# An expert MLP with a rotation behind it: the Gelu rows in their PSUM banks, four slots for the fp16 halves

### What is the reference?

```
h = gelu(x @ Wi[e] + bi[e])              # 128x512 times 512x2048
o = h @ Wo[e] + bo[e]                    # 128x2048 times 2048x512
r = o + x
y = (r - mean(r)) * rsqrt(var(r) + 1e-12) * gamma[e] + beta[e]
out = rotation of y in pairs (0,1) and (2,3) of each four numbers, by theta and phi of the sequence
```

### What does the change do?

The step `z_bank` writes its result back into the PSUM bank that it read. Gelu works in place in that bank, the Copy to the high half and the low half's step read it there, and the SBUF tile `hid` goes (setup uses the space of `hT16`). `h16` has one slot for each of the four banks, so ACT waits for the transpose of the same bank of the sequence before. PE may write a bank again only after `lo_group` has read it: a new semaphore `s_free` is raised by an `engine_nop` of DVE behind each `lo_group`, and `first_product` waits for it in place of `s_z`.

```
--- before.py
+++ after.py
@@ -74,7 +74,6 @@
     Q = 4
     QN = H * I // P // Q
     XB = 6
-    HB = 2
     WO_SPLIT = 2
     assert T == P and S == P and H == BANK and E % 2 == 0 and NB == Q == KH
 
@@ -95,8 +94,7 @@
         staged = sb("staged", [P, 2, QN])
         bi_all = sb("bi_all", [P, 2, I])
         bgb_all = sb("bgb_all", [P, 2, 3, H])
-        hid = sb("hid", [P, I])
-        h16 = sb("h16", [P, HB, 2, BANK], F16)
+        h16 = sb("h16", [P, NB, 2, BANK], F16)
         hT16 = sb("hT16", [P, NB, 2, GC, P], F16)
         xbuf = sb("xbuf", [P, XB, H])
         x16 = sb("x16", [P, 2, H], F16)
@@ -129,6 +127,7 @@
         boot_ps = pb("boot_ps", [P, BANK])
 
 
+        hid = hT16[:].rearrange("p n a c t -> p (n a c t)").bitcast(F32)
         keys_i = hid[:, 0:129].bitcast(I32)
         iota_i = hid[:, 132:261].bitcast(I32)
         keys_e = hid[:, 264:393]
@@ -179,6 +178,7 @@
         s_xlo = sem("s_xlo")
         s_g1 = sem("s_g1")
         s_z = sem("s_z")
+        s_free = sem("s_free")
         s_gelu = sem("s_gelu")
         s_hT = [sem(f"s_hT{i}") for i in range(NB)]
         s_hhi = sem("s_hhi")
@@ -254,7 +254,7 @@
                 sp.wait_ge(s_hlo[n], 1)
                 sp.sem_clear(s_hlo[n])
                 sp.dma_start_transpose(hT16[:, n].rearrange("p a c t -> p (a c) t"),
-                                       h16[:, n % HB].rearrange("p a t -> p (a t)")).then_inc(s_hT[n], 16)
+                                       h16[:, n].rearrange("p a t -> p (a t)")).then_inc(s_hT[n], 16)
 
             def iteration(s, k, inner=False):
                 if there(s, -1, inner):
@@ -466,17 +466,15 @@
                 a.activation(x16[:, 0, :], x_of(s), ACT.Copy, scale=SX).then_inc(s_xhi, 1)
 
             def gelu_bank(s, k, n):
-                hb = hid[:, n * BANK:(n + 1) * BANK]
+                bank = z_ps[:, n, :]
                 act.wait_ge(s_z, s * NB + n + 1)
-                a.activation(hb, hb, ACT.Gelu).then_inc(s_gelu, 1)
+                a.activation(bank, bank, ACT.Gelu).then_inc(s_gelu, 1)
                 act.wait_ge(s_gelu, s * NB + n + 1)
 
 
-                if n >= HB:
-                    act.wait_ge(s_hT[n - HB], (s + 1) * 16)
-                elif not isinstance(s, int) or s >= 1:
-                    act.wait_ge(s_hT[n - HB + NB], s * 16)
-                a.activation(h16[:, n % HB, 0, :], hb, ACT.Copy, scale=HSCALE[k]).then_inc(s_hhi, 1)
+                if not isinstance(s, int) or s >= 1:
+                    act.wait_ge(s_hT[n], s * 16)
+                a.activation(h16[:, n, 0, :], bank, ACT.Copy, scale=HSCALE[k]).then_inc(s_hhi, 1)
 
             def store(s):
                 b = slot_value(act, BATCH, s, S - 1)
@@ -624,7 +622,7 @@
 
                 dve.wait_ge(s_g1, s * NB + n + 1)
                 hb = slice(n * BANK, (n + 1) * BANK)
-                v.scalar_tensor_tensor(out=hid[:, hb], in0=z_ps[:, n, :], scalar=ZS,
+                v.scalar_tensor_tensor(out=z_ps[:, n, :], in0=z_ps[:, n, :], scalar=ZS,
                                        in1=row(bi_all, b, hb), op0=ALU.mult, op1=ALU.add).then_inc(s_z, 1)
 
             def lo_x(s):
@@ -633,10 +631,10 @@
                                        op0=ALU.mult, op1=ALU.subtract).then_inc(s_xlo, 1)
 
             def lo_group(s, k, n):
-                hb = slice(n * BANK, (n + 1) * BANK)
                 dve.wait_ge(s_hhi, s * NB + n + 1)
-                v.scalar_tensor_tensor(out=h16[:, n % HB, 1, :], in0=hid[:, hb], scalar=HSCALE[k], in1=h16[:, n % HB, 0, :],
+                v.scalar_tensor_tensor(out=h16[:, n, 1, :], in0=z_ps[:, n, :], scalar=HSCALE[k], in1=h16[:, n, 0, :],
                                        op0=ALU.mult, op1=ALU.subtract).then_inc(s_hlo[n], 1)
+                v.engine_nop().then_inc(s_free, 1)
 
             os, mean, var, t, rstd = ln[:, 0:1], ln[:, 1:2], ln[:, 2:3], ln[:, 3:4], ln[:, 4:5]
 
@@ -818,7 +816,7 @@
                             last.then_inc(s_g1, 1)
 
             def first_product(s, j, n, b):
-                pe.wait_ge(s_z, (s - 1) * NB + n + 1)
+                pe.wait_ge(s_free, (s - 1) * NB + n + 1)
                 cs = slice(n * BANK, (n + 1) * BANK)
                 for k in range(KH):
                     for a, w in PASSES:
```

### Where does the old version spend its time?

One profiled execution on the slowest core, in us unless ns is written; L12 is line 12 of the kernel. 1 busy time (PEld: TensorE's weight loads), 2 busy tenths in 40 slices (PEclk: granted clock), 3 DMA queues, 4 the chain that ended last, 5 costly groups with the idle time before them and its releaser, 6 DMA issues.

```text
span 3021.5 us, 54615 instructions
## 1 busy us (share of the span) xinstructions
PE 2744.7 (91%) x12306; PEld 1220.8 (40%) x12307; DVE 2377.5 (79%) x5177; ACT 887.4 (29%) x1433; POOL 1603.3 (53%) x1619
## 2 busy tenths in 40 slices
PE   2888999889999989998999999999889989999998
PEld 1333444334444434433444444444334433444443
DVE  4688878877778887888877888878887788877777
ACT  4222332223332223322333222222223222233332
POOL 4879727973017974479700478706876479700000
PEclk9899999999999999999999999999999999999999
DMA  4546445655444655546544446545465546534343
GB/s 161 139 115 166 114 132 123 161 129 126 87 101 126 159 132 128 132 111 170 118 108 91 125 114 170 128 105 142 121 153 142 132 105 164 123 87 91 80 94 70
DMA packets 742560, 375.89 MB, mean 124 GB/s; under 512 B 682816, under 2 KB 682944, under 8 KB 733824
## 3 DMA queue, kind: packets, MB, share of 16 engines
q1 hardware_dynamic: 677568, 173.95, 29.9%
q0 software_dynamic: 25984, 130.29, 13.2%
q10 hardware_dynamic: 38976, 71.32, 7.3%
HBM read 174.13 MB, written 33.55 MB: 69 GB/s over the span
## 4 chain that ended last, share of the span: by engine, by line
PE 29%; DVE 29%; DMA 23%; issue 11%; DVEq 6%; ACTq 1%; POOL 1%; ACT 1%; SPq 0%; POOLq 0%
DMA xbuf<-in_x 16%; PE z_ps L825 15%; PE o_ps L841 14%; DVE h L638 7%; DMA hT<-h 5%; DVEq L195 3%; DVE xbuf L671 2%; DVE hid L627 2%; DVE x L632 2%; DVE ln L665 2%; DVE ln L667 2%; DVE xbuf L654 1%; DVE y L686 1%; DVE turned L683 1%; DMA xT<-x 1%
## 5 line engine op out<-in xcount | busy, mean ns | idle before, releaser
L825 PE MATMUL z_ps<-wi,xT 128*128 x6096 | 1449.0, 389 | 173.3 <-DMA xT<-x 119.5
L841 PE MATMUL o_ps<-wo,hT 128*128 x6144 | 1423.8, 382 | 47.7 <-DMA hT<-h 35.0
L825 PEld LDWEIGHTS z_ps<-wi,xT 128*128 128x128 f16 x6096 | 607.8, 100 | 945.7 <-issue 287.9
L841 PEld LDWEIGHTS o_ps<-wo,hT 128*128 128x128 f16 x6144 | 605.0, 98 | 791.0 <-issue 86.2
L471 ACT ACTIVATE hid<-hid 128x512 f32<-128x512 f32 x512 | 322.0, 629 | 1507.4 <-DVE hid L627 1506.2
L638 DVE SCALAR_TENSOR_TENSOR h<-hid,tok,h 128x512 f16<-128x512 f32 x512 | 494.4, 966 | 43.5 <-ACT h L479 31.0
L405 POOL TENSOR_TENSOR wi<-staged 128x512 f32<-128x512 f32 x112 | 133.8, 1195 | 650.1 <-DVE xbuf L648 639.1
L479 ACT ACTIVATE h<-hid,tok 128x512 f16<-128x512 f32 x512 | 369.6, 722 | 281.1 <-DMA hT<-h 262.0
L627 DVE SCALAR_TENSOR_TENSOR hid<-z_ps,tok,bi_all 128x512 f32<-128x512 f32 x512 | 382.2, 747 | 80.1 <-DVE y L686 28.1
L338 POOL TENSOR_SCALAR staged<-staged,wscale 128x512 f32<-128x512 f32 x224 | 197.7, 883 | 20.9
L646 DVE TENSOR_SCALAR ln<-inv,ex 128x1 f32 (+1 forms) x128 | 27.3, 214 | 211.5 <-issue 173.8
(11 more groups left out here) (124 smaller groups left out, 1771.3 us busy)
## 6 DMA issues: line engine op xcount, KB each, us to landing
staged<-in_L_cond_Wi POOLq DMA_DIRECT2D x56, 1024.0 KB, 5.7
staged<-in_L_cond_Wo POOLq DMA_DIRECT2D x56, 1024.0 KB, 6.1
xbuf<-in_x ACTq DMA_DIRECT2D x128, 256.0 KB, 2.7
out<-y ACTq DMA_DIRECT2D x128, 256.0 KB, 2.2
hT<-h SPq DMA_TRANSPOSE x512, 3.1
bi_all<-in_L_cond_bi POOLq DMA_DIRECT2D x7, 1024.0 KB, 7.5
wi<-in_L_cond_Wi SPq DMA_DIRECT2D x4, 1024.0 KB, 8.7
wo<-in_L_cond_Wo ACTq DMA_DIRECT2D x4, 1024.0 KB, 11.7
```

What stands on the lines that cost most here:

```text
L825: last = t.matmul(z_ps[:, n, :], xT16[:, j, a, k, :], wi16[:, bass.ds(b, 1), w, k, cs], start=(k == 0 and (a, w) == PASSES[0]), stop=(k == ...
L841: last = t.matmul(o_ps[:, j, :], hT16[:, n, a, c, :], wo16[:, bass.ds(b, 1), w, n * GC + c, :], start=(n == 0 and c == 0 and (a, w) == PAS ...
```

### What were the times without the change?

| | |
|---|---|
| median of 3 runs | 3019.91 us (3019.14 to 3029.54) |
| the profiled execution's own time | 3023.2 us |
| its span, first to last instruction | 3021.5 us |
| busy share of the span: PE, DVE, ACT, POOL | 91%, 79%, 29%, 53% |
| mean granted clock of TensorE | 0.97 |

### What did the forecast say?

DVE was taken as the bound where POOL works, PE where it rests. Terms of -72 - 30 - 8 + 9 = -101 us, from 3023.2 profiled and less 3.3 to the median, gave 2920 us, range 2860 to 2995.

### Faster or slower?

Change in run time: -4.8%.

The changed kernel takes 2878.32 us in the median of four runs (2875.63 to 2884.75), against 3022.14 us for the kernel before: a ratio of 0.9524, with a 95% interval of 0.9499 to 0.9548. That is 144 us faster.

A forecast was written before the change was run, and what follows sets the result against it.

The forecast's parts named there:

- DVE is the bound where POOL works: Where POOL works, DVE is late and PE waits; 203 of 283 us lost lie in 14 windows with POOL busy.
- PE is the bound where POOL rests: Where POOL rests, PE runs at its own pace, 465 matmuls in 100 us, 20.6 us a sequence.
- The low half reads PSUM: DVE's low half falls from 966 to 750 ns, 111 us less on DVE; -72 us of kernel time.
- the factor of 0.65: Share of the 111 us saved on DVE's low half that was taken to come back as kernel time: -72 us.
- Four slots: Waits of ACT, and of DVE for ACT, for a free slot go: -30 us, bounds 0 and -77.
- POOL is held up less: POOL is busy 82 us less as DVE's low half leaves its way: -8 us, bounds 0 and -12.
- The nop: 512 added engine_nops on DVE and their semaphore cost +9 us, bounds 4 and 60.
- Reading and writing one bank in one pass: Rival: DVE's bias step runs at half rate, 0.53 us more a pass; slower, 3140 us, chance 0.08.
- The longer hold of the bank: PE's wait for `s_free` before the first product ends before the wait standing behind it: 0 us.
- DMA keeps the time: Rival: the transposes' own delay sets PE's stalls and DVE's gain goes idle; about 2990 us, chance 0.14.
- More than the sum: Rival: PE's lowered clock recovers with the stalls and two thirds of 283 us come back; 2840 us, chance 0.09.

The follow-up runs named there:

- PSUM alone: The changed kernel with two slots for the halves in place of four, Gelu rows still in PSUM: 2931.2 us, ratio 0.9691 to the kernel before.
- the run with five nops: The changed kernel with five engine_nops behind each low half in place of one: 2885.6 us, ratio 0.9538 to the kernel before.
- The extra pass: A second, unread bn_stats per sequence added to four kernels: before 3164.2 us, two slots with PSUM 3070.3, four slots with SBUF 3079.9, changed 2947.8.
- carried-on kernel: The changed kernel with residual, moments, normalising and rotation products in the second product's bank, turned products in setup's bank: 2795.1 us, ratio 0.9236 to the kernel before.

### Why was the prediction right, point by point?

- *DVE is the bound where POOL works*: right. PE's waits for x, without the one of 12 us in setup, fall as DVE's passes get out of POOL's way: 107 us before, 65 with PSUM alone, 47 with both halves, 2.6 with the other passes moved as well. The step from 65 to 47 is not safe, since the run with five nops, 7 us slower than the changed kernel, has 72.6. The four slots alone leave them at 106; their gain shows in PE's waits for hT, in its busy time and in the windows with POOL at work.
- *PE is the bound where POOL rests*: only with four slots. With two, PE made 457 matmuls in 100 us in the mean, against 462 with four; the 465 that I took as PE's pace is the highest window of all. The 2.6 us ahead of L646, put down to "issue", stood in the earlier trace rows, and I counted them as DVE's idle time. They were part of its path: with four slots DVE waits there for PE instead.
- *The low half reads PSUM*: the mechanism and the duration were right (744 ns measured, 750 taken). The Trainium skill ("SBUF — State Buffer", section "Who interferes with whom") has the rule behind it: a DVE instruction with at most one SBUF input, outside the modes that use both of its ports, does not contend with GpSimd, and one with two SBUF inputs contends with a GpSimd instruction that reads SBUF. The rows agree, with 743 ns beside 1063 for L670 in one stretch. The size was not right: with POOL's term and the nop the prediction gives -72 - 8 + 9 = -71 us for this half, and it measured -95. The term that was too small is the factor of 0.65. If POOL's 8 us stay and the nops cost 2, then 89 of the 111 us came back, a factor of 0.8; this is an estimate, since the worth of POOL's time and of ACT's shorter passes was not separated from it. Why it is 0.8 is not shown. The extra pass shows that a microsecond more on DVE can cost more than one, and I had argued only for a discount (iterations at PE's pace, late transposes). But it does not measure the factor: it cost 1.5 at both kernels with two slots, by which the 111 us would have brought about 165.
- *Four slots*: -30 taken, -48 measured, inside the bounds of 0 and -77. I had left PE's waits for the late transposes standing, and with four slots alone those for hT fell from 35.0 to 20.6 us. The gain at rest, some 5 us, was not in the sum either.
- *POOL is held up less*: 82 us less of POOL predicted, 115 measured; with the other passes moved as well it is 231, where the prediction had 222 for all of them. What this alone is worth in time was not separated from the low half's own term.
- *The nop*: +9 taken; about +2 by the run with five, which is not clear of zero.
- *Reading and writing one bank in one pass*: 755 ns against 747, 8 ns x 512 = 4 us on DVE. The slower rival, 0.53 us a pass, falls, and the passes of the carried-on kernel (759 ns) say the same. The Trainium skill's larger overhead for PSUM ("Perfetto Trace Analysis", section "Optimizing Scalar/DVE Operations") would, by an estimate from its figures, have put 65 ns on a pass; these rows show 8 ns on the bias step, whose write moved to PSUM, and the low half, of which one read moved, at 744 against 747. For ACT the same section of the Trainium skill has the smaller overhead on PSUM, by an estimate from its figures 42 ns less. Here Gelu became shorter by 47 ns and the Copy by 35, so for ACT the direction agrees.
- *The longer hold of the bank*: PE waited 17.6 us for the nop in 11 cases. 11.5 us of it is the wait in setup that the kernel before has too, at 12.2 us and put down to x. That leaves 6 us in ten waits: nearly nothing, as predicted. (In the kernel before, PE waited 19.8 us for the bias step.)
- *DMA keeps the time* falls by the carried-on kernel: the DMAs are the same, and PE's wait for x is gone. *More than the sum* had 2840 (two thirds of 283 us taken from 3020 would be 2831); the time lies between it and the forecast. Part of what it said is there: PE's busy time for the same matmuls fell by 36 us, at a mean granted clock of 0.97 before and 0.98 after. The sum has no term of its own for this. How much of the 42 us it explains is not separated.

What stays open: a few windows of the carried-on kernel with POOL at work still have fewer matmuls than at rest (404 to 432 in four of them), and I did not follow that up. Open as well are the path by which an added microsecond comes to cost 1.5 with two slots, and the part of the clock in the gain.

### What carries over to other kernels?

Where VectorE and GpSimd work at the same time, look for VectorE passes whose mean is longer than their time in a stretch with GpSimd at rest, and put one of their two tensors into PSUM if a bank can be held long enough: this freed both engines here. When an engine is late and in order, a microsecond added to it can cost more than a microsecond: here 1.5 with a ring of two buffers, and 1.1 and 0.75 with four; what went beyond a microsecond arose where GpSimd worked. So check the ring before you discount a gain, and ask whether idle time called "issue" is part of the engine's path.

### What did the runs show of the hardware that was not expected?

- A VectorE pass that reads and writes the same PSUM bank costs 755 to 759 ns for 128x512, against 747 to 751 for the same pass into SBUF; ScalarE's Gelu in place in PSUM takes 582 ns against 629 in SBUF.
- With a step of two elements in PSUM the 128x256 sums take 418 ns, as in SBUF with GpSimd at rest (419).
- An `engine_nop` on VectorE took 13 ns, and 2048 of them about 7 us of the kernel's time, which is not clear of noise.
